# Routing of the first expert stage moved into the linear attention's steps

## The diff under test

The first expert stage's own routing code goes. The class `Routing` is made for it as well, opened ahead of the linear attention, with three row buffers (`depth` 3; the second expert stage keeps 2). The linear attention is written out without loops, in B + 4 = 12 steps: step n does batch n's projection and batch n-1's quotients as before, for the routing the stats of batch n-2 (last in VectorE's step), the norm of batch n-3, and choice, ranks and scatters of batch n-4. The attention's own norm has its stats ahead and its apply moved from VectorE to ScalarE. The choice of experts stands ahead of the mask in VectorE's step. The expert weights are loaded, and the idle tiles filled, at the start of the linear attention's block. The expert stage that follows is the common `experts_routed` with nothing left over to route, in a block of its own behind a barrier.

```diff
-def linear_attention(nc, k):
+def linear_attention(nc, k, io, route, weights):
+    STEP_COUNT = B + 4
...
         @block.sync
         def _(sp):
-            st.credit(sp)
+            load_weights(sp, io, weights.W1, weights.W2, weights.loaded)
+            route.fill_idle(sp)
+            route.fill_ends(sp)
...
         @block.gpsimd
...
+            power(0)
             for p in range(2):
                 pool.memset(vone[:, p, :, P:QUOT], 1.0).then_inc(ones_set.sem, 1)
-            walk(pool, lambda n, p: norm.powers(pool, n, p), lambda n, p: None)
+            power(1)
+            power(2)
+            route.prepare(pool)
+            for n in range(3, B):
+                power(n)
+            for n in range(2, STEP_COUNT):
+                if routed(n - 2):
+                    route.power(pool, n - 2)
+                if routed(n - 4):
+                    route.number(pool, n - 4)
+                    for i in range(2 * T):
+                        route.scatter(pool, n - 4, i)
...
         @block.scalar
...
+            apply(0)
+            for n in range(STEP_COUNT):
+                if n < B:
+                    copy_xT(n)
+                if routed(n - 3):
+                    route.apply(act, n - 3)
+                if n < B:
+                    exponent_q(n)
+                if routed(n - 4):
+                    route.exponent(act, n - 4)
+                if n < B:
+                    exponent_k(n)
+                    copy_v(n)
+                if n + 1 < B:
+                    apply(n + 1)
+                if routed(n - 3):
+                    route.copy_xT(act, n - 3, ps_x)
+                if 0 < n <= B:
+                    copy_quotients(n - 1)
+                if routed(n - 3):
+                    route.repeat(act, n - 3)
...
         @block.tensor
...
-            walk_woven(pe, body)
+            pe.wait_ge(ones_set.sem, 3)
+            for n in range(STEP_COUNT):
+                if n < B:
+                    turn_x(n)
+                if 0 < n <= B:
+                    sums(n - 1)
+                if n < B:
+                    project(n)
+                if routed(n - 4):
+                    route.rank(pe, n - 4, ps_x)
+                if 0 < n <= B:
+                    quotient(n - 1)
+                if routed(n - 3):
+                    if routed(n - 4):
+                        pe.wait_ge(route.steps.sem, route.steps.at(n - 4, route.PLACED))
+                    route.turn(pe, n - 3, ps_x)
+                if 0 < n <= B:
+                    output(n - 1)
+                if routed(n - 3):
+                    last = min(n, B - 1)
+                    pe.wait_ge(eq_ready.sem, eq_ready.at(last))
+                    pe.wait_ge(phi.sem, phi.at(last, 1))
+                    route.gate(pe, n - 3, ps_q)
...
         @block.vector
...
+            for n in range(4):
+                stats(n)
+            for n in range(STEP_COUNT):
+                if 0 <= n - 2 < B:
                     add(n - 2)
+                if routed(n - 4):
+                    route.read_logits(dve, n - 4, ps_q)
+                if n in (1, 2):
+                    stats(2 * n + 2)
+                    stats(2 * n + 3)
+                if n == 4:
+                    dve.wait_ge(route.set_up.sem, 5)
+                if routed(n - 4):
+                    route.choose(dve, n - 4)
+                if 0 < n <= B:
+                    mask(n - 1)
+                if n < B:
+                    phi_q(n)
+                if routed(n - 4):
+                    route.gates(dve, n - 4)
+                    route.aim(dve, n - 4, ps_x)
+                if 0 < n <= B:
+                    divide(n - 1)
+                if n < B:
+                    phi_k(n)
+                if routed(n - 2):
+                    dve.wait_ge(added.sem, added.at(n - 2))
+                    route.stats(dve, n - 2)
+            route.table(dve)
...
-def experts(nc, k, io, name):
...
-def experts_routed(nc, k, io, name, route):
+def experts_routed(nc, k, io, name, route, left_over, weights=None):
...
-        if "lin" in todo:
-            linear_attention(nc, k)
-        if "moe1" in todo:
-            experts(nc, k, io, "moe1")
-        if "soft" in todo:
-            with Stage(nc, "route") as st:
-                st.ctx.callback(st.clear)
-                route = Routing(st, k)
-                soft_attention(nc, k, route)
-                experts_routed(nc, k, io, "moe2", route)
+        with Stage(nc, "route1") as st:
+            st.ctx.callback(st.clear)
+            route = Routing(st, k, 3, IDLE)
+            route.table_tiles(st)
+            weights = Kept()
+            weights.W1 = st.sb("W1", [P, E, F], F32)
+            weights.W2 = st.sb("W2", [P, E, C * P], F32)
+            weights.loaded = st.counter("loaded")
+            linear_attention(nc, k, io, route, weights)
+            experts_routed(nc, k, io, "moe1", route, (), weights)
+        with Stage(nc, "route2") as st:
+            st.ctx.callback(st.clear)
+            route = Routing(st, k, 2, 0)
+            soft_attention(nc, k, route)
+            experts_routed(nc, k, io, "moe2", route, (B - 1,))
```

More of the change, by code:

```diff
@@ L295, in linear_attention @@
         kv_view = ps_kv.rearrange("p b (j f) -> p (b j) f", j=2)
+        bn = st.sb("bn", [P, T, 6], F32)
+        mv = st.sb("mv", [P, B, T, 2], F32)
+        tmp = st.sb("tmp", [P, T], F32)
+        minus_half = st.sb("minus_half", [P, T], F32)
+        rstd = st.sb("rstd", [P, B, T], F32)
+        shift = st.sb("shift", [P, B, T], F32)
+        entry = st.sb("entry", [P, 2, T, P], F32)
+        xT = st.sb("xT", [P, 2, S], F32)
         eq = st.sb("eq", [P, S], F32)
@@ L307, in linear_attention @@
         aT = st.sb("aT", [P, 2, S], F32)
-        ones_set = st.counter("ones_set", 2)
-        q_ready = st.counter("q_ready")
[L310 to L319, removed]
+        ones_set = st.counter("ones_set", 3)
+        stats_done = st.counter("stats_done", 2)
+        powered = st.counter("power_steps", 4)
+        normed = st.counter("normed")
+        x_turned = st.counter("x_turned")
+        xT_ready = st.counter("xT_ready")
+        q_ready = st.counter("q_ready")
+        kv_ready = st.counter("kv_ready")
+        eq_ready, ek_ready, v_ready = st.counter("eq_ready"), st.counter("ek_ready"), st.counter("v_ready")
+        phi = st.counter("phi", 4)
+        sums_ready = st.counter("sums_ready")
+        masked = st.counter("masked")
+        numden_ready = st.counter("numden_ready")
+        divided = st.counter("division_steps", 3)
+        q_turned = st.counter("quotients_turned")
+        aT_ready = st.counter("aT_ready")
+        out_ready = st.counter("out_ready")
+        added = st.counter("added")
         block = st.block()
@@ L323, in _, with power @@
         def _(sp):
-            st.credit(sp)
+            load_weights(sp, io, weights.W1, weights.W2, weights.loaded)
+            route.fill_idle(sp)
+            route.fill_ends(sp)
         @block.gpsimd
         def _(pool):
-            norm.setup(pool)
+            def power(n):
+                pool.wait_ge(stats_done.sem, stats_done.at(n))
+                need(pool, powered, powered.at(n - 1))
+                pool.tensor_scalar(tmp[:, :], mv[:, n, :, 1], 1e-5, None, ALU.add).then_inc(powered.sem, 1)
+                pool.wait_ge(powered.sem, powered.at(n, 1))
+                pool.tensor_tensor(rstd[:, n, :], tmp[:, :], minus_half[:, :], ALU.pow).then_inc(powered.sem, 1)
+                pool.wait_ge(powered.sem, powered.at(n, 2))
+                pool.tensor_scalar(tmp[:, :], mv[:, n, :, 0], -1.0, None, ALU.mult).then_inc(powered.sem, 1)
+                pool.wait_ge(powered.sem, powered.at(n, 3))
+                pool.tensor_tensor(shift[:, n, :], tmp[:, :], rstd[:, n, :], ALU.mult).then_inc(powered.sem, 1)
@@ L329, in _ @@
+            pool.memset(minus_half[:, :], -0.5).then_inc(ones_set.sem, 1)
+            pool.wait_ge(ones_set.sem, 1)
+            power(0)
             for p in range(2):
                 pool.memset(vone[:, p, :, P:QUOT], 1.0).then_inc(ones_set.sem, 1)
-            walk(pool, lambda n, p: norm.powers(pool, n, p), lambda n, p: None)
[L333 to L340, removed]
+            power(1)
@@ L342, in _, with apply @@
+            power(2)
[9 more added lines that the diff above has]
+                        route.scatter(pool, n - 4, i)
         @block.scalar
         def _(act):
-            def front(n, p):
-                feed.scalar(act, n, p, kv_ready, kv_ready.at(n - 2))
+            def apply(n):
+                act.wait_ge(powered.sem, powered.at(n))
+                need(act, x_turned, x_turned.at(n - 2))
+                for j in range(T):
+                    ins = act.activation(entry[:, n % 2, j, :], k.x[:, n * T + j, :], ACT.Identity, bias=shift[:, n, j:j + 1],
+                                         scale=rstd[:, n, j:j + 1])
+                ins.then_inc(normed.sem, 1)
@@ L360, in _, with turn_x @@
```

(191 more changed lines are left out.)

474 lines of the change are left out of this document (62 added, 412 removed).

## The program it belongs to

```python
def _phi(x):
    return jax.nn.elu(x) + 1.0
# layer 1: linear attention on the layer-normed x, 16 heads of 8
KV = jnp.einsum('bhsd,bhse->bhde', k_phi, v_h)
K_sum = k_phi.sum(axis=2)
numerator = jnp.einsum('bhsd,bhde->bhse', q_phi, KV)
denominator = jnp.einsum('bhsd,bhd->bhs', q_phi, K_sum)[..., None]
out = numerator / (denominator + EPS)
...
# layer 2: for each row h (layer-normed x), E = 8 experts, F = 512
# logits = h @ Wr; the two best experts e1, e2, weighted by softmax of their two logits
# out = g1 * relu(h @ W1[e1]) @ W2[e1] + g2 * relu(h @ W1[e2]) @ W2[e2]
```

## Where the time went without the edit

| | |
|---|---|
| median of 3 runs | 1789.77 us (1784.56 to 1794.93) |
| the profiled execution's own time | 1788.7 us |
| its span | 1786.9 us |
| mean granted TensorE clock | 0.864 |
| busy over the span: PE, DVE, ACT, POOL | 73%, 59%, 44%, 47% |

### One profiled run, no edit

How to read it: one execution, slowest core, us unless ns; L and a number is a source line. 1 busy time by engine, 2 the same in 40 slices (tenths; PEclk the granted TensorE clock), 3 DMA queues, 4 the chain that set the end, 5 groups by cost and what they waited for, 6 DMA issues and landing times. The chain is left out here.

```text
span 1786.9 us, 35875 instructions
## 1 busy us (share of the span) xinstructions
PE 1312.7 (73%) x11164; PEld 843.2 (47%) x11165; DVE 1062.8 (59%) x3130; ACT 782.2 (44%) x1310; POOL 838.6 (47%) x1235
## 2 busy tenths in 40 slices
PE   5763239982898888871899348888899995957486
PEld 3552139971233333331899323333355554724364
DVE  2655335444988887832355466676766625749765
ACT  1221113221266666670233116667655555734274
POOL 2116755542243555574455266676644314446252
PEclk9985569995599999995899758899899998978698
DMA  3004122225433333104222400000000000000001
GB/s 107 0 2 135 42 62 68 67 74 139 95 81 74 75 85 80 52 22 128 61 68 67 123 1 1 1 1 1 1 2 2 2 2 1 1 0 1 1 1 48
DMA packets 86673, 79.27 MB, mean 44 GB/s; under 512 B 11775, under 2 KB 76543, under 8 KB 86240
## 3 DMA queue, kind: packets, MB, share of 16 engines
q1 hardware_dynamic: 75858, 56.63, 12.5%
q0 software_dynamic: 8704, 17.97, 3.1%
q10 hardware_dynamic: 1980, 3.00, 0.8%
HBM read 46.07 MB, written 31.48 MB: 43 GB/s over the span
## 5 line engine op out<-in xcount | busy, mean ns | idle before, releaser
L1564 ACT ACTIVATE grp_pt<-ps 128x1024 f32<-128x1024 f32 (+2 forms) x320 | 244.5, 799 | 217.5 <-PE ps L1641 139.4
L2497 DVE TENSOR_REDUCE soft_mx<-ps 128x2 f32<-128x1024 f32 (+3 forms) x256 | 201.2, 818 | 52.1 <-PE ps L2313 51.1
L2191 ACT ACTIVATE soft_pt<-ps 128x768 f32<-128x768 f32 (+1 forms) x192 | 166.9, 882 | 90.3 <-PE ps L2346 88.1
L2098 POOL TENSOR_SCALAR_AFFINE_SELECT soft_pt<-soft_pt 128x256 f32<-128x256 f32 (+1 forms) x192 | 92.5, 484 | 168.4 <-ACT soft_pt L2191 167.7
L1661 PE MATMUL ps<-grp_pt,grp_vpad 128*32 128x160 f32 (+4 forms) x2048 | 146.7, 395 | 15.9 <-POOL grp_pt L1506 15.7
L1506 POOL TENSOR_SCALAR_AFFINE_SELECT grp_pt<-grp_pt 128x256 f32<-128x256 f32 (+1 forms) x192 | 102.8, 544 | 75.6 <-ACT grp_pt L1564 74.5
L680 POOL DMA_INDIRECT products<-moe_product,moe_rows_in x72 | 77.2, 1073 | 74.9 <-DVE moe_product L852 69.4
L1164 POOL DMA_INDIRECT products<-moe_product,moe_rows_in x72 | 77.6, 1077 | 73.3 <-DVE moe_product L1270 71.8
L1641 PE MATMUL ps<-grp_qst,grp_kst 32*128 32x160 f16 (+4 forms) x1024 | 96.7, 280 | 8.2 <-ACT grp_pt L1564 5.9
L707 ACT ACTIVATE moe_hid<-ps 128x512 f32<-128x512 f32 x72 | 42.9, 597 | 125.2 <-PE ps L744 119.0
L2365 PE MATMUL ps<-soft_pt,soft_vpad 128*32 128x512 f32 (+3 forms) x1024 | 91.1, 451 | 6.1 <-DVE route_placed L1031 2.8
(11 more groups left out here) (402 smaller groups left out, 3130.3 us busy)
## 6 DMA issues: line engine op xcount, KB each, us to landing
moe_rows_in<-sorted_rows SPq DMA_DIRECT2D x144, 65.0 KB, 1.8
moe_back<-products SPq DMA_DIRECT2D x16, 512.0 KB, 7.2
soft_kst<-soft_scratch_k SPq DMA_DIRECT2D x32, 192.0 KB
moe_W<-in_W SPq DMA_DIRECT2D x2, 2048.0 KB
moe_W<-in_W SPq DMA_DIRECT2D x16, 256.0 KB
soft_scratch_q<-soft_parts SPq DMA_DIRECT2D x16, 192.0 KB, 2.8
soft_qst<-soft_scratch_q SPq DMA_DIRECT2D x32, 96.0 KB
soft_scratch_k<-soft_parts SPq DMA_DIRECT2D x14, 192.0 KB, 2.8
```

Of the source, the lines that this page charges most:

```text
L1564: act.activation(at.pair(pt[:, s % 2, :], pair, seg)[:, :, 0:w], ring[(chunks_before(m) + c) % 2][:, :, 0:w], ACT.Exp, scale=scale).then_i ...
L2098: pool.affine_select(e, e, [[0, 2 if seg < 2 else 4], [1, P]], ALU.is_ge, 0.0, 0, -1).then_inc(kept.sem, 1)
L2191: act.activation(LATENT.pair(pt[:, s % 2, :], pair, seg)[:, :, 0:w], ring[second_turn(n, c) % RING3][:, :, 0:w], ACT.Exp, scale=scale).the ...
L2497: ins = dve.tensor_reduce(mx[:, tile, half, :, r], ring[first_turn(n, d) % RING3][:, :, at:at + keys], AX.X, ALU.max)
```

## A guess before measuring

The prediction took GpSimd to bound the routing at 12.63 us a batch; scatters ending 55 us earlier, less a 2.25 us barrier, a similar clearing and 3 us for VectorE, gave 48 us off: 1742 us, between 1729 and 1759.

## Timing with the edit

Run time went down by 2.8%.

The changed kernel takes 1739.08 us (1737.7 to 1740.37, 4 runs), the kernel before 1787.44 us on the same chip: a ratio of 0.9723 with a 95% interval of 0.969 to 0.9756, so 48 us less. The profiled execution has a span of 1737.0 us where it was 1786.9, and a granted TensorE clock of 0.877 where it was 0.864.

What follows compares the result with a forecast made beforehand.

Steps and rivals of the forecast that it cites:

- the sum: Whole kernel: scatters end 55 us earlier, less the new barrier, one more clearing and 3 us for VectorE; net 48 us off.
- 12.63 us a batch: Woven routing: GpSimd's pace from first scatter to last, with woven steps expected at about 12.5 us.
- The rival: Woven steps: in-order waits between TensorE, ScalarE and VectorE set the pace; slower overall was given a chance of 0.02.
- The first scatter was put at 92 us: Start of scatters: waits for the end of step 4, behind batch 2's power steps in GpSimd's order; about 92 us.
- The end was put at 189 us: End of scatters: near 189 us, where it was 243.93, so 55 us less.
- the prediction's terms give 97.0: First scatter to last: eight batches at 12.63 us, the last two about 2 us shorter without power steps.
- The price of the new barrier: Between last scatter and expert stage: a barrier at 2.25 us, as between the two stages before.
- the term of 4.5: Between last scatter and expert stage: the 2.25 us barrier plus one more clearing of semaphores costing about as much.
- The 3 us set aside for VectorE steps over GpSimd's pace: Woven steps: VectorE steps coming out a little over GpSimd's pace were to cost another 3 us.
- the terms against the gain: Losses set against the 55 us: barrier, one more clearing and 3 us for VectorE steps, 7.5 us together.
- The prediction's strongest way to end slower: Eight woven steps: in-order waits make each some 7 us longer, about 56 us, giving 1798 us; chance of slower 0.02.

## Afterwards

### Why the prediction was right

It gave 1742 us, between 1729 and 1759; the kernel takes 1739.08 us, 48 us less than before. The mechanism was right. That the number is as close owes something to luck, as two errors in the sum cancel (below).

**The cause.** The gain is the overlap of GpSimd's scatters with the attention. The scatters of sorted rows took GpSimd 96.65 us in a stage of their own, from 147.28 to 243.93 us, while it was nearly idle in the attention. Woven in, they start at 93.60 and end at 188.93, 55.0 us earlier. With all other parts of the change kept and only the routing moved behind the attention the kernel took 1789.95 us, 0.9997 of the kernel before (0.9982 to 1.0011). There the other parts brought the last scatter forward by 4.3 us, and the longer way from it to the first product took that back.

**The pace.** The prediction took 12.63 us a batch, set by GpSimd. Measured: 13.0 to 13.2 us for the first three batches, 12.5 to 12.6 for the next two, and 9.8 to 10.7 for the last three, which run without the four small operations of a later batch's norm (the power steps). From the first scatter on GpSimd never waits for another engine, and two idle memsets on GpSimd, 3.60 us a batch together, added 26 us of the possible 28.8, in one run. The rival, that in-order waits between the engines set the pace, fails for the kernel as it is.

**The dates.** The first scatter was put at 92 us, behind the stats that end step 4, the first of the attention's steps that routes a batch, as the power steps come first in GpSimd's order. The trace shows that wait, 9.00 us until 90.96, when the stats are done, and the scatter at 93.60. The end was put at 189 us and is 188.93. Two small errors cancel. The scatters start 1.6 us late: steps 0 to 3 end at 80.0 us, not 78, and step 4 takes 10.97 us, not 12.5, and the scatter starts 2.65 us behind its end. The eight batches then take 95.3 us where the prediction's terms give 97.0: three batches are short for want of power steps, not two, and that outweighs the slower first three.

**The mis-sized terms.** The price of the new barrier was read from the one between the two stages before, 2.25 us, plus about as much for one more clearing. But that barrier followed a stage in which GpSimd issues no DMA; its drain there ended at 103.4 us, 26 us before the block's end. Here its drain at the block's end lasts 5.3 us past the last scatter, and the same 5.3 us stands in four more kernels that keep the attention and the expert stage in two blocks. From last scatter to first fetch it takes 8.7 us where it was 2.55: 6.1 us for the term of 4.5. With attention and expert stage in one block, and SyncE's eight fills of the regions' ends moved to ScalarE, it was 3.2 us; with the fills moved and the two blocks kept it stayed at 8.95. Another 0.5 us goes between fetch and first product (10.5 against 10.0). TensorE starts that work at a granted 0.5 (1.2 GHz) in both kernels, and by the granted clock of the stretches it rose 8.0 us behind the fetch before and 10.1 us behind it now. The 3 us set aside for VectorE steps over GpSimd's pace did not come. So the terms against the gain were 7.5 us in the prediction and 6.6 us in the trace, and the two wrong ones nearly cancel. The sum by measurement is 55.0 - 6.1 - 0.5 = 48.4 us up to the first product, and 1.5 us more in all later stages together.

The Trainium skill, "Perfetto Trace Analysis", DMA Instruction — SWDGE (GPSIMD), says that the recorded end of a DMA issued by GpSimd is the end of its descriptor writing and not of the data's movement. The traces agree: in the kernel with two blocks and the fills on ScalarE, which had issued them by 183.1 us, data still moved at 61 GB/s from 189.9 to 191.0 us, behind the recorded end of the last scatter at 189.88. They also show that this is the smaller part of the 8.7 us: in the changed kernel no data moves from 190 to 194 us while the drain lasts, and in the one block the fetch started 3.2 us behind the last scatter.

**How near the rival was.** Two extra operations of 0.69 us each on VectorE in each of the eight steps that route a batch cost about 8 us. The prediction's strongest way to end slower was woven steps some 7 us longer, by in-order waits. It did not happen, but with that little extra work two steps went from 13.1 and 14.4 us to 17.9. A part of it is TensorE's clock: from 97.8 to 102.3 us in that run TensorE did hardly more than four transposes twice, between waits for VectorE, and at about 102.4 the granted clock fell from 1.0 (2.4 GHz) to 0.5 (1.2 GHz). TensorE's busy time was 3.4 us longer in each of the two steps, the other engines waited for its matmuls, and GpSimd for them, 7.11 us at once. The two steps also hold waits whose cause the trace does not name (the longest 4.2 us, of ScalarE), so how much of the 8 us is the clock's stays open. The changed kernel itself shows a short such stretch (clock 0.5 from about 126 to 129 us, in a step of 14.35 us), which GpSimd hides.

The Trainium skill, "TensorE: Matmul & The Clock Gate", HAM oscillation, describes a kernel in which TensorE's waits for DMA bring the clock down again and again, so that each burst of matmuls starts at the lower clock. The trace agrees, with waits for VectorE in the place of DMA: in that run the clock was back at 1.0 by 110 us and fell again at about 116, while TensorE waited from 113.7 to 117 us, and the matmuls from 117 us on ran at 0.5.

### What to carry to other kernels

When one engine has a long serial job (here 64 indirect DMAs at 1.27 us) that needs the results of a stage batch by batch, find the stage in which that engine is idle and start the job there; what counts is how much earlier its first piece starts (53.7 us here), and its own pace does the rest. Price a block's end by one in which the same engines issue the same kind of work: a drain of GpSimd behind its DMAs, which here held the block 5.3 us, is not the drain of an idle one. And where two chains run side by side at nearly one pace, look at how close the second one is, as a little more work, with a fall of TensorE's clock behind it, can make it the first.

### What was not expected of the hardware

GpSimd's drain at the block's end took 5.3 us past the last indirect DMA's recorded end in all five kernels with two blocks (drains of 15.34 to 15.36 us, each issued about 10 us before that end). In the changed kernel no data moved in the last 4 us of it, and in the one block the fetch, which waits for every scatter to have landed, started 3.2 us after the last one. So the landing of the rows is not what the drain lasts for; what it is stays open.

The eight fills of 65 KB took SyncE 20.5 us to issue in the changed kernel, 8.8 us before it, and 8.5 us in the second expert stage of the same trace. In the slow stretch some of SyncE's register operations and moves took 0.70 us each; in the kernel before, none of those around the fills took more than 0.10 us. In the kernel with the memsets on GpSimd the fills took 10.1 us, with the two stages in one block 24.8. They were off the path in the changed kernel: moved to ScalarE, they left its time at 1738.0 us. The cause stays open.

An addition of 1.4 us a step on VectorE, which has slack, cost about 8 us, in part by way of TensorE's clock.
